# Attention's K tiles roped and normalized on VectorE, Q's and K's transposes copied out by ScalarE, transposes one slot later: a pre-norm transformer layer on eight cores

## Chip, cores and metric

The kernel runs on the 8 cores of one Trainium2 chip. Each core computes one of the 8 sequences of the batch, with all weights; nothing is exchanged between cores. The metric is the device time in microseconds (us) of the slowest core.

## The reference, cut to what matters

Per sequence: S = 2048 tokens, D = 2048, H = 16 heads of DK = 128, latent size DL = 512, rope on the first 64 features of a head, feed-forward size 8192.

```python
ln = (x - mean) / sqrt(var + 1e-5)
q = rmsnorm(ln @ wq) * q_norm_w                      # per head, then rope on q[..., :64]
latent = ln @ w_kv_down
v = latent @ wv
k = rmsnorm(concat(rope(latent @ w_k_rope), latent @ w_k_nope)) * k_norm_w
attn = softmax(causal(q @ k.T / sqrt(128)))
x = x + (attn @ v) @ wo
ln = layernorm(x)
h = round(ln @ W1.T / 0.1)                           # clipped to 16 bits
out = x + gelu(h * 0.1) @ W2.T
```

## The kernel before

Each engine has its own program, and semaphores order them. Heads are taken in 4 groups g of 4 heads (512 columns), tokens in 16 chunks of 128.

*Start and filling stage.* For each of the 16 chunks, VectorE (DVE) takes statistics of x (`stats`), GpSimd (POOL) takes the power -0.5 (`ln_pow`), DVE the shift (`shift`), ScalarE (ACT) applies it (`apply`, L1075), TensorE (PE) transposes (`ln_t`, L1171 and L1177), and ACT and DVE copy the two halves out of PSUM (L1102, `ln_copy` L784). Then PE makes the chunk's latents (L, L1197), group 0's Q tile (L1204), and K and V tiles from the latents (L1225, L1231). The first four chunks go quarter by quarter of the weights, as these land; PE transposes chunk 4 ahead of the third quarter (`if p == 2: ln_t(4)`). SP loads x chunks: chunk 4 after the last quarter of wkv has landed, chunk 5 after the second of wqa, chunk 6 after the fourth (`d_q0[3]`). Slots of this stage have the numbers -15 to -1.

*Attention.* Slots 0 to 287 take four (head, 256 queries, 128 keys) tiles each. PE's order in slot n, with a = n - 2:

```python
if live and kind_of(a) == "B": weigh(2 * a)
score(n)                                   # 4 matmuls into a pair of banks
for j in range(max(len(evs), len(ps))):    # evs: transposes of the slot, ps: pieces of projections
    if j < len(evs): trans(*evs[j])
    if j < len(ps): piece(*ps[j])
if live and kind_of(a) != "B": weigh(2 * a)
weigh(2 * a + 1)                           # probabilities times V
```

ACT takes exponential n (L1132) and then evacuates Q and K tiles that ended in slot n. DVE's slot is, in this order: `av_out` of a unit that ended (L892, L896), `mask(n - 1)` (L905), V copies (L856), norms, copies of the slot's transposes (`t_out`), reductions (`reduce_rope`), and an `av_out` of kind C. While group g is attended, group g + 1's Q, K and V tiles are projected in pieces of four matmuls, as `plan()` lays out: mostly Q in the first two thirds of the 72 slots, mostly K and V with one tile in nearly every slot in the last third, where the units (2qq + 2 key tiles) are also shortest.

*A Q or K tile's way.* PE's piece ends in slot s; ACT writes its square (`sqf`, L1093, one buffer) and the tile in bf16 (`tok`, L1097, four buffers, tile m in m % 4; tile m waits for the transpose of m - 4). DVE in slot s + 1 reduces (L820) and adds epsilon (L822); POOL takes the power (`root`, L667). Rope and norm stand where `ON_DVE` says: all Q tiles and three K tiles of group 0 on DVE (rope L834 to L838, norm L845 and L847, in slot s + 2), the other 61 K tiles on POOL (rope L656 to L661, norm L673 and L675). Then PE transposes the four heads into bank 7 (`trans`, L1256) in slot `TSLOT`, which is s + 3 for Q and s + 4 for K, and DVE copies them to qT or kT with the norm's weight as scale (L868, L872). Bank 7 holds one transpose: `trans` j waits until copy j - 1 is done (`s_TE`). Transposes of attention's output (L1261, copies L877 and L881) and of the later layer norm (L1267) use the same bank and the same order, `TSEQ`.

*After attention.* Output projection, second layer norm, and the feed-forward part in 4 blocks of 512 tokens (L1433 and L1461) with weights from a ring. POOL issues the casts of these weights to bf16 (`cast`, L615) during attention.

Of the kernel before, what the change touches and what calls it, by code (L numbers as in the profile page):

```python
# [222 lines left out]
V_LATE = [e for e in range(len(PROJ)) if PROJ[e][0] == "V" and PROJ[e][3] >= 0]  # L223
VIDX = {e: i for i, e in enumerate(V_EARLY)}
VIDX.update({e: i for i, e in enumerate(V_LATE)})
ON_DVE = [PROJ[e][0] == "Q" or (PROJ[e][1] == 0 and PROJ[e][2] in (10, 12, 14)) for e in NT]
RANK = []
_c = {True: 0, False: 0}
for _m in range(len(NT)):
# [3 lines left out]
for _m, _e in enumerate(NT):  # L233
    _k, _g, _t, _s = PROJ[_e]
    if _s == -15:
        RED_LATE.append(_m)
        TSLOT[_m] = -14 if _t < 2 else -13
        continue
    RED.setdefault(_s + 1, []).append(_m)
    if _s < 0:  # L240
        TSLOT[_m] = {13: -2, 14: -1, 15: 1}.get(_t, _s + 1) if _k == "K" else _s + 1
    else:
        NORM.setdefault(_s + 2 if ON_DVE[_m] else _s + 1, []).append(_m)
        TSLOT[_m] = _s + (3 if _k == "Q" else 4)


W_END = {i: PROJ[EIDX["W", 3, 4 * i + 3]][3] for i in range(NWT // 4)}
# [15 lines left out]
T_AT = {}  # L263
for _s, _o, _k, _a, _b in TSEQ:
    T_AT.setdefault(_s, []).append((_k, _a, _b))


def t_of(kind, g, t):
# [67 lines left out]
def build_nc():  # L336
# [98 lines left out]
    def view(ap, off, dims):  # L435
        return bass.AP(ap.tensor, ap.offset + off, [[ap.ap[0][0], 128]] + dims)
# [11 lines left out]
    with contextlib.ExitStack() as stk:  # L448
# [81 lines left out]
        def sync_prog(sy):  # L530
# [12 lines left out]
            for c in range(4, 16):  # L543
                if c == 4:
                    sy.wait_ge(d_kv[3], 16)
                if c == 5:
                    sy.wait_ge(d_q0[1], 16)
                if c == 6:
                    sy.wait_ge(d_q0[3], 16)
                sy.wait_ge(s_ln, XPREV[c] + 1)  # L550
                load_x(c)

# [54 lines left out]
        def gpsimd_prog(g):  # L607
# [38 lines left out]
            ln_pow(3)  # L646
            g.memset(vt[:, :, :, 128:129], 1.0).then_inc(s_cst, 1)

            def key_rope(m):
                b = tok[m % 4]  # L650
                tc = PROJ[NT[m]][2]
                xv = view(b, 0, [[128, 4], [16, 2], [1, 16]])
                g.wait_ge(s_tk, m + 1)
                if RANK[m] >= 1:
                    g.wait_ge(s_ng, RANK[m])
                g.tensor_tensor(gt1, xv, view(ck, tc * 16, [[0, 4], [0, 2], [1, 16]]), OP.mult)  # L656
                g.tensor_tensor(gt2, xv, view(sk, tc * 16, [[0, 4], [0, 2], [1, 16]]), OP.mult
                                ).then_inc(s_g1, 1)
                g.wait_ge(s_g1, RANK[m] + 1)
                g.tensor_tensor(gt1[:, :, 0, :], gt1[:, :, 0, :], gt2[:, :, 1, :], OP.add)  # L660
                g.tensor_tensor(gt1[:, :, 1, :], gt1[:, :, 1, :], gt2[:, :, 0, :], OP.subtract  # L661
                                ).then_inc(s_g2, 1)
# [3 lines left out]
                g.wait_ge(s_red, m + 1)  # L666
                g.tensor_tensor(rs[m % 4], se[m % 4], half, OP.pow).then_inc(s_rs, 1)  # L667

            def key_norm(m):
                b = tok[m % 4]  # L670
                g.wait_ge(s_rs, m + 1)
                g.wait_ge(s_g2, RANK[m] + 1)
                g.tensor_tensor(b[:, :, 0:32], view(gt1, 0, [[32, 4], [1, 32]]),  # L673
                                view(rs[m % 4], 0, [[1, 4], [0, 32]]), OP.mult)
                g.tensor_tensor(b[:, :, 32:128], b[:, :, 32:128],  # L675
                                view(rs[m % 4], 0, [[1, 4], [0, 96]]), OP.mult
                                ).then_inc(s_ng, 1)
# [2 lines left out]
            g.memset(qwc[0:32, :], 1.0).then_inc(s_cst, 1)  # L680
            g.wait_ge(s_bnd, 1)
            g.tensor_tensor(brt, bnd, posh, OP.pow).then_inc(s_brt, 1)
            for k in range(4, 7):
                ln_pow(k)
            for m in RED_LATE:
                root(m)
            for s in range(-14, END):
                c = s - P0
                for m in RED.get(s, []):
                    if not ON_DVE[m]:  # L690
                        key_rope(m)
                    root(m)
                    if not ON_DVE[m]:
                        key_norm(m)
                if 0 <= c + 3 < 16:
                    ln_pow(c + 3)
                if s == -4:
# [44 lines left out]
        def vector_prog(v):  # L742
# [115 lines left out]

            def t_out(kind, a, b):
                j = TIDX[kind, a, b]  # L860
                v.wait_ge(s_T, j + 1)
                if kind == "m":
                    pk, q, tc, slot = PROJ[NT[a]]
# [81 lines left out]
            stats(5)  # L945
            shift(5)
            ln_copy(4)
            stats(6)
            v.wait_ge(s_cst, 3)
            for j in range(4):  # L950
                if j == 2:
                    ln_copy(5)
                    t_out(*T_AT[-14][0])
                if j == 3:
                    shift(6)
                    t_out(*T_AT[-14][1])
                reduce_rope(RED_LATE[j])
                norm(RED_LATE[j])
            stats(7)
            for s in range(-13, 0):  # L960
                c = s - P0
                if c + 2 < 16:
                    shift(c + 2)
                evs = T_AT.get(s, [])
                red = RED.get(s, [])
# [10 lines left out]
                if c + 1 < 16:  # L976
                    ln_copy(c + 1)
                for kind, a, b in evs[:1]:
                    t_out(kind, a, b)
# [7 lines left out]
                for kind, a, b in evs[1:]:  # L987
                    t_out(kind, a, b)

            for n in range(0, END):  # L990
# [75 lines left out]
        def scalar_prog(s):  # L1066
# [11 lines left out]
            def evac(e):  # L1078
# [10 lines left out]
                else:  # L1089
# [5 lines left out]
                    if m >= 4:  # L1095
                        s.wait_ge(s_T, TIDX["m", m - 4, 0] + 1)
                    s.activation(view(tok[m % 4], 0, [[1, 512]]), bank[BANK[e]], AF.Copy  # L1097
                                 ).then_inc(s_tk, 1)

            def first_half(k):  # L1100
# [14 lines left out]
            for e in ENDED[-15][4:]:  # L1115
                evac(e)
            for c in range(4, 18):
                for j, e in enumerate(ENDED.get(c + P0, [])):
                    evac(e)
                    if j == 0 and c + 1 < 16:  # L1120
                        first_half(c + 1)
                        if c + 2 < 16:
                            apply(c + 2)

            s.wait_ge(s_nb, 1)
            for n in range(0, END):
                if n < NSLOT:
                    lo, hi = exp_span(n)
                    s.wait_ge(s_S, n + 1)
                    if n >= 3:  # L1130
                        s.wait_ge(s_av, 2 * (n - 3) + 2)
                    s.activation(pt[n % 3][:, lo:hi], pair[n % 2][:, lo:hi], AF.Exp, bias=nb,  # L1132
                                 scale=ROOT_DK).then_inc(s_exp, 1)
                for e in ENDED.get(n, []):
                    if PROJ[e][0] in "QK":
                        evac(e)
# [28 lines left out]
        def tensor_prog(t):  # L1165
# [178 lines left out]
                    if p == 3:  # L1344
                        mm.then_inc(s_pj, 1)
            for p in range(4):
                if p == 2:
                    ln_t(4)
                t.wait_ge(d_q0[p], 16)
                for c in range(4):  # L1350
# [182 lines left out]
```

## Time and profile before

| what | value |
|---|---|
| median of 3 runs (range) | 2834.56 us (2832.78 to 2924.06) |
| the profiled execution's own time | 2833.17 us |
| its span, first to last instruction, slowest core | 2831.6 us |
| spans of the 8 cores | 2824.2 to 2831.6 us |
| mean granted TensorE clock of the cores | 0.994 to 0.997 |
| busy: PE, DVE, ACT, POOL | 2719.0, 952.8, 698.5, 409.6 us |

The rows below are of the slowest core. Busy time of an engine is that of its instructions; for PE and its weight loads (PEld) ends are modelled. Idle time is put down to the semaphore event that ended it ("<-"). PEclk is the granted clock as a share of 2.4 GHz.

### The profile page before, as it was taken

The page shows a single profiled execution, that of the slowest core. Times are in us where ns is not written, and L with a number is a line of the kernel's source. Part 1 is how long each engine was busy: PE and PEld are TensorE (multiplying, and loading weights), DVE is VectorE, ACT ScalarE, POOL GpSimd, SP SyncE. Part 2 cuts the span into 40 slices and gives each one's busy share as a digit, 9 for nine tenths or more (in the row PEclk, how much of TensorE's full clock was granted, in tenths as well). Part 3 has the DMA queues.
Part 4 walks back from the last instruction along what each step waited for, and adds up shares of the span by engine and source line. Part 5 has one row for each costly group of instructions (what it writes and reads, how often), then busy time and mean ns, then how long its engine had stood idle before and what let it go on. Part 6 is the DMA issues. An engine that isn't in the chain of part 4 may idle for free.

```text
span 2831.6 us, 45836 instructions; the slowest of 8 cores (2824.2 to 2831.6 us)
## 1 busy us (share of the span) xinstructions
PE 2719.0 (96%) x16095; PEld 1417.9 (50%) x16384; DVE 952.8 (34%) x2217; ACT 698.5 (25%) x885; POOL 409.6 (14%) x711
## 2 busy tenths in 40 slices
PE   6889999898899999999999999999999999999999
PEld 4656656565665444444444444444444444444444
DVE  4765665656545543330002331001332001332000
ACT  3546656566653112110001110000111000111000
POOL 1455564735400000000000000000000000000000
PEclk9999999999999999999999999999999999999999
DMA  9138976876986729975655445655445665445562
GB/s 225 61 76 112 106 105 98 113 113 105 151 161 160 214 111 238 227 199 179 185 180 170 150 151 184 196 184 170 150 155 165 200 187 177 150 155 165 182 197 89
DMA packets 114619, 445.63 MB, mean 157 GB/s; under 512 B 13792, under 2 KB 20192, under 8 KB 106208
## 3 DMA queue, kind: packets, MB, share of 16 engines
q1 hardware_dynamic: 90432, 335.72, 38.0%
q0 software_dynamic: 14752, 90.19, 22.5%
q10 hardware_dynamic: 9216, 16.78, 1.8%
q8 instruction: 141, 2.31, 0.3%
q14 instruction: 78, 0.64, 0.1%
HBM read 499.25 MB, written 100.66 MB: 212 GB/s over the span
## 4 chain that ended last, share of the span: by engine, by line
PE 88%; POOL 3%; issue 3%; DVE 2%; DMA 2%; DVEq 1%; ACT 1%; POOLq 0%; SPq 0%; ACTq 0%
PE b L1461 16%; PE sp L1461 16%; PE b L1433 16%; PE sp L1433 16%; PE b L1204 6%; PE sp L1413 5%; PE b L1328 3%; PE sp L1299 3%; PE b L1241 2%; POOL rs L667 2%; DMA wqa<-wqp 1%; PE b L1231 1%; PE b L1256 1%; DVEq L821 1%; PE b L1225 1%
## 5 line engine op out<-in xcount | busy, mean ns | idle before, releaser
L1145 ACT ACTIVATE act<-t 128x512 bf16<-128x512 f32 x256 | 161.1, 629 | 1382.2 <-DVE t L1046 1382.2
L1461 PE MATMUL b<-wr,act 128*128 128x512 bf16 x2008 | 441.2, 379 | 2.1
L1461 PE MATMUL sp<-wr,act 128*128 128x512 bf16 x2008 | 441.2, 379 | 2.1
L1433 PE MATMUL sp<-ln2T,wr 128*128 128x512 bf16 x2006 | 440.3, 379 | 2.2
L1433 PE MATMUL b<-ln2T,wr 128*128 128x512 bf16 x2006 | 440.1, 379 | 2.2
L1132 ACT ACTIVATE pt<-sp,nb 128x1024 bf16<-128x1024 f32 (+2 forms) x288 | 306.6, 1068 | 223.6 <-PE sp L1299 205.1
L1461 PEld LDWEIGHTS b<-wr,act 128*128 128x128 bf16 x2048 | 200.4, 98 | 241.6
L1461 PEld LDWEIGHTS sp<-wr,act 128*128 128x128 bf16 x2048 | 200.4, 98 | 241.6
L1433 PEld LDWEIGHTS b<-ln2T,wr 128*128 128x128 bf16 x2048 | 200.4, 98 | 241.6
L1433 PEld LDWEIGHTS sp<-ln2T,wr 128*128 128x128 bf16 x2048 | 200.3, 98 | 241.4
L1328 PE MATMUL b<-vt,pt 128*128 128x129 bf16 x2176 | 174.0, 221 | 12.1 <-DVE avt L896 11.0
L1328 PEld LDWEIGHTS b<-vt,pt 128*128 128x128 bf16 x2176 | 146.9, 98 | 76.7 <-issue 19.2
L1041 DVE TENSOR_SCALAR t<-b 128x512 f32<-128x512 f32 x128 | 88.5, 692 | 278.3 <-PE b L1433 278.3
L1041 DVE TENSOR_SCALAR t<-sp 128x512 f32<-128x512 f32 x128 | 88.5, 692 | 275.7 <-PE sp L1433 275.7
L667 POOL TENSOR_TENSOR rs<-se,half 128x4 f32<-128x4 f32 x128 | 140.2, 1095 | 253.2 <-DVE se L822 253.2
L1063 DVE TENSOR_TENSOR xr<-sp,xr 128x512 f32<-128x512 f32 x32 | 22.1, 692 | 418.9 <-PE sp L1461 418.9
L1063 DVE TENSOR_TENSOR xr<-b,xr 128x512 f32<-128x512 f32 x32 | 22.1, 692 | 418.8 <-PE b L1461 418.8
L1204 PE MATMUL b<-wqa,lb 128*128 128x512 bf16 x599 | 151.2, 384 | 4.0 <-DVE vt L856 1.8
L1046 DVE TENSOR_SCALAR t<-t 128x512 f32<-128x512 f32 x256 | 109.5, 428 | 42.9 <-issue 42.7
L1299 PE MATMUL sp<-qT,kT 128*128 128x256 bf16 x768 | 120.2, 274 | 0.0
L820 DVE TENSOR_REDUCE ss<-sqf 128x4 f32<-128x512 f32 x128 | 86.7, 678 | 18.7 <-ACT sqf L1093 18.4
L1413 PE MATMUL sp<-lb,qT 128*128 128x512 bf16 x385 | 89.3, 379 | 0.6
(154 smaller groups left out, 2241.7 us busy)
## 6 DMA issues: line engine op xcount, KB each, us to landing
wr<-w1b SPq DMA_DIRECT2D x256, 512.0 KB, 4.0
wr<-w2b SPq DMA_DIRECT2D x256, 512.0 KB, 4.3
w1b<-w1p POOLq DMA_DIRECT2D x64, 512.0 KB, 11.7
w2b<-w2p POOLq DMA_DIRECT2D x64, 512.0 KB, 9.2
xa<-x SPq DMA_DIRECT2D x16, 1024.0 KB, 8.4
xd<-x SPq DMA_DIRECT2D x16, 1024.0 KB, 7.6
x2s<-xd SPq DMA_DIRECT2D x16, 1024.0 KB, 5.1
xr<-x2s SPq DMA_DIRECT2D x64, 256.0 KB, 4.7
```

The lines of the kernel that those rows point to most:

```text
L667: g.tensor_tensor(rs[m % 4], se[m % 4], half, OP.pow).then_inc(s_rs, 1)
L820: v.tensor_reduce(ss[m % 4], sqf, axis=AX, op=OP.add).then_inc(s_sq, 1)
L1041: v.tensor_scalar(t1[k % 2], bank[4 * (tb % 2) + fc % 4], M32, -M32, OP.add, OP.add).then_inc(s_f1a, 1)
L1046: v.tensor_scalar(t2[k % 2], t1[k % 2], 32767.0, -32768.0, OP.min, OP.max).then_inc(s_f1b, 1)
L1132: s.activation(pt[n % 3][:, lo:hi], pair[n % 2][:, lo:hi], AF.Exp, bias=nb, scale=ROOT_DK).then_inc(s_exp, 1)
L1145: s.activation(act[:, fc, :], t2[fc % 2], AF.Gelu_apprx_tanh, scale=0.1).then_inc(s_gel, 1)
L1204: return t.matmul(bank[BANK[e]], lb[:, tc, dc, :], (wqb if g == 1 else wqa)[:, dc, :], start=(dc == 0), stop=(dc == 15))
L1299: mm = t.matmul(o[:, p * 256:p * 256 + 256], key, q_block(4 * g + hh, 2 * qq, 2), start=True, stop=True)
L1328: mm = t.matmul(bank[4][:, qc * 129:qc * 129 + 129], pt[n % 3][:, at:at + 128], vt[:, kt, hh, :], start=(first and qc == qcs[0]), stop=(fi ...
L1413: mm = t.matmul(bank[wi % 4], q_block(h, c, 1), wo_of(dq, h), start=(h == 0), stop=(h == 15))
L1433: mm = t.matmul(bank[4 * (tb % 2) + fc % 4], wt[:, dc * 128:(dc + 1) * 128], ln2T[:, dc, (3 - tb) * 512:(4 - tb) * 512], start=(dc == 0), ...
L1461: return t.matmul(bank[b0 + tcl], act[:, fc, tcl * 128:(tcl + 1) * 128], wt[:, fs * 512:(fs + 1) * 512], start=(fc == 0), stop=(fc == 63))
```

## The change

Six edits. (1) `ON_DVE`: K tiles of groups 1 to 3 go to DVE, Q tiles 1 and 3 of group 0 to POOL; `key_rope` and `key_norm` become `pool_rope` and `pool_norm`, which take Q's tables too. (2) `TSLOT`: in attention a Q or K tile is transposed one slot later, where the tile four places on ends late enough to leave its buffer and K isn't needed sooner; K tiles 13 and 14 of group 0 one slot later too. (3) Copies of Q and K transposes from slot 4 on move from DVE (`t_out`) to ACT (`head_out`), between exponential n and the slot's evacuations. (4) DVE's order before slot -13 is written out anew: Q tiles 0 and 1 go ahead of `stats(6)`, copies of transposes ahead of `stats(7)` and `shift(7)`; POOL's order follows. (5) x chunk 6 is loaded after wqa's third quarter, and `ln_t(4)` moves from the third quarter to the fourth. (6) ACT computes an exponential of `posh`, which nothing reads after, at c = 16, ahead of slot -2's evacuations.

```diff
-ON_DVE = [PROJ[e][0] == "Q" or (PROJ[e][1] == 0 and PROJ[e][2] in (10, 12, 14)) for e in NT]
+ON_DVE = [(PROJ[e][0] == "Q" and not (PROJ[e][1] == 0 and PROJ[e][2] in (1, 3))) or
+          (PROJ[e][0] == "K" and (PROJ[e][1] > 0 or PROJ[e][2] in (10, 12, 14))) for e in NT]
...
-        TSLOT[_m] = {13: -2, 14: -1, 15: 1}.get(_t, _s + 1) if _k == "K" else _s + 1
+        TSLOT[_m] = {13: -1, 14: 0, 15: 1}.get(_t, _s + 1) if _k == "K" else _s + 1
...
         TSLOT[_m] = _s + (3 if _k == "Q" else 4)
+        _next = PROJ[NT[_m + 4]][3] if _m + 4 < len(NT) else NSLOT
+        if _next >= TSLOT[_m] + 2 and (_k == "Q" or FIRST_S[_g, _t] >= TSLOT[_m] + 2):
+            TSLOT[_m] += 1
...
+def on_act(kind, a):
+    return kind == "m" and TSLOT[a] >= 4
...
                 if c == 6:
-                    sy.wait_ge(d_q0[3], 16)
+                    sy.wait_ge(d_q0[2], 16)
...
-            for k in range(4, 7):
-                ln_pow(k)
-            for m in RED_LATE:
+            ln_pow(4)
+            ln_pow(5)
+            for j, m in enumerate(RED_LATE):
+                if not ON_DVE[m]:
+                    pool_rope(m)
                 root(m)
-            for s in range(-14, END):
+                if not ON_DVE[m]:
+                    pool_norm(m)
+                if j == 1:
+                    ln_pow(6)
+            ln_pow(7)
+            for s in range(-13, END):
...
             def t_out(kind, a, b):
                 j = TIDX[kind, a, b]
+                if on_act(kind, a):
+                    return
...
-            stats(6)
-            v.wait_ge(s_cst, 3)
-            for j in range(4):
-                if j == 2:
-                    ln_copy(5)
-                    t_out(*T_AT[-14][0])
-                if j == 3:
-                    shift(6)
-                    t_out(*T_AT[-14][1])
-                reduce_rope(RED_LATE[j])
-                norm(RED_LATE[j])
+            v.wait_ge(s_cst, 3)
...
+            early(0)
+            early(1)
+            ln_copy(5)
+            t_out(*T_AT[-14][0])
+            stats(6)
+            early(2)
+            t_out(*T_AT[-14][1])
+            shift(6)
+            early(3)
+            ln_copy(6)
+            t_out(*T_AT[-13][0])
             stats(7)
+            t_out(*T_AT[-13][1])
+            shift(7)
...
+            def head_out(m):
+                kind, q, tc, slot = PROJ[NT[m]]
+                s.wait_ge(s_T, TIDX["m", m, 0] + 1)
+                src = view(bankh[7], 0, [[128, 4], [1, 128]])
+                if kind == "Q":
...
+                    s.activation(dst, src, AF.Identity, scale=qwc).then_inc(s_TE, 1)
+                else:
+                    if q >= 1:
+                        s.wait_ge(s_S, LAST_S[q - 1, tc] + 1)
+                    s.activation(kT[:, :, tc * 128:(tc + 1) * 128], src, AF.Identity,
+                                 scale=kwc
+                                 ).then_inc(s_TE, 1)
...
             for c in range(4, 18):
+                if c == 16:
+                    s.wait_ge(s_nb, 1)
+                    s.activation(posh, posh, AF.Exp)
...
+                for kind, a, b in T_AT.get(n, []):
+                    if on_act(kind, a):
+                        head_out(a)
                 for e in ENDED.get(n, []):
...
-                if p == 2:
+                if p == 3:
                     ln_t(4)
```

## Rows read from the trace of the kernel before

**Rows 1.** Windows: length, busy time (count) by engine, clock, DMA share, GB/s.
```profile
62.35:95.67 33.32, 23.90 (x233) 15.72 (x234) 24.98 (x69) 13.66 (x19) 11.20 (x15) 0.89 0.42 140
221.00:885.00 664.00, 611.45 (x5342) 407.91 (x5433) 390.19 (x1108) 408.04 (x484) 299.45 (x504) 0.99 0.83 122
885.00:2832.00 1947.00, 1931.35 (x8973) 886.14 (x9153) 422.51 (x749) 188.26 (x270) 18.18 (x34) 1.00 0.57 174
...
210.95:217.78 6.83, 3.74 (x13) 1.79 (x15) 4.79 (x12) 3.62 (x7) 5.33 (x9) 0.50 0.00 1
```
The engines stand in the order PE, PEld, DVE, ACT, POOL, here and in rows 8.

**Rows 2.** Waits of PE, 221 to 885 us: total us, times, longest.
```profile
PE b L1328 <- DVE avt L896: 8.7, 13, 1.4
PE b L1256 <- POOL tok L675: 8.0, 9, 2.0
PE b L1256 <- DVE tok L847: 6.4, 10, 1.1
...
PE b L1261 <- DVE kT L872: 3.5, 7, 1.6
PE b L1256 <- DVE qT L877: 2.6, 6, 0.9
```

**Rows 3.** Timeline, 30 to 101 us: start, us, what [idle before <-releaser].
```profile
54.56 0.61 PE L1171 MATMUL sp<-ident,lna 128*128 128x128 bf16 x8 [1.72 <-ACT lna L1075]
...
69.03 0.38 PE L1256 MATMUL b<-ident,tok 128*128 128x128 bf16 x4 [2.04 <-DVE tok L847]
...
88.77 0.48 DVE L868 TENSOR_SCALAR qT<-b,qwc 128x512 bf16<-128x512 bf16 x1
...
89.51 0.58 PE L1256 MATMUL b<-ident,tok 128*128 128x128 bf16 x4 [4.83 <-DVE qT L868]
```

**Rows 4.** Chain that ended last, its start: start, us, what.
```profile
15.92 38.60 DMA wqa<-wqp
54.63 7.85 DMA xa<-x
```

**Rows 5.** Timeline, 196 to 222 us.
```profile
213.82 0.59 PE L1256 MATMUL b<-ident,tok 128*128 128x128 bf16 x4 [3.28 <-POOL tok L675]
...
218.91 0.82 POOL L675 TENSOR_TENSOR tok<-tok,rs 128x384 bf16<-128x384 bf16 x1
```

**Rows 6.** Timeline, 430 to 450 us: a Q tile on DVE, an exponential, an `avt`.
```profile
437.34 0.68 DVE L820 TENSOR_REDUCE ss<-sqf 128x4 f32<-128x512 f32 x1
...
437.93 1.11 ACT L1132 ACTIVATE pt<-sp,nb 128x1024 bf16<-128x1024 f32 x1 [1.07 <-PE sp L1299]
...
438.21 0.29 DVE L834 TENSOR_TENSOR rt<-tok,cq 128x128 f32<-128x128 bf16 x1
...
439.06 0.28 DVE L905 TENSOR_TENSOR pt<-pt,tri 128x256 bf16<-128x256 bf16 x1
...
439.76 0.29 DVE L845 TENSOR_TENSOR tok<-rt,rs 128x128 bf16<-128x128 f32 x1 [0.42 <-POOL rs L667]
...
440.44 0.16 DVE L892 RECIPROCAL rl<-b 128x2 f32<-128x2 f32 x1
...
440.68 0.42 DVE L896 TENSOR_TENSOR avt<-b,rl 128x256 bf16<-128x256 f32 x1
```

**Rows 7.** Timeline, 546 to 572 us: a V copy and an output copy.
```profile
552.33 0.68 DVE L856 CAST vt<-b 128x512 bf16<-128x512 f32 x1
...
552.93 0.41 DVE L877 COPY qT<-b 128x512 bf16<-128x512 bf16 x1
```

**Rows 8.** Windows of three blocks of slots, columns as in rows 1.
```profile
362.40:383.60 21.20, 19.34 (x181) 13.08 (x183) 16.98 (x47) 15.14 (x22) 18.46 (x36) 1.00 0.78 109
...
533.50:559.30 25.80, 21.29 (x199) 14.33 (x199) 18.77 (x50) 17.04 (x23) 18.25 (x36) 1.00 1.06 118
...
714.70:737.90 23.20, 21.29 (x199) 14.36 (x201) 18.42 (x50) 17.05 (x23) 16.96 (x34) 1.00 1.12 171
```

**Rows 9.** Line L847, its instructions: ns least/median/most, first and last start.
```profile
L847 DVE TENSOR_TENSOR tok<-tok,rs x67: 545/553/901, 68.3 to 689.1; 128x384 bf16<-128x384 bf16 x67
```

**Rows 10.** Groups by form: busy us, mean ns, idle before.
```profile
L1097 ACT ACTIVATE tok<-b 128x512 bf16<-128x512 f32 x114 | 67.8, 594 | 0.0
```

More of the change, by code:

```diff
@@ L647, in gpsimd_prog, with pool_rope @@
             g.memset(vt[:, :, :, 128:129], 1.0).then_inc(s_cst, 1)
-            def key_rope(m):
+            def pool_rope(m):
                 b = tok[m % 4]
-                tc = PROJ[NT[m]][2]
+                kind, q, tc, slot = PROJ[NT[m]]
                 xv = view(b, 0, [[128, 4], [16, 2], [1, 16]])
+                if kind == "Q":
+                    ct = view(cq, tc * 32, [[0, 4], [16, 2], [1, 16]])
+                    st = view(sq, tc * 32, [[0, 4], [16, 2], [1, 16]])
+                else:
+                    ct = view(ck, tc * 16, [[0, 4], [0, 2], [1, 16]])
+                    st = view(sk, tc * 16, [[0, 4], [0, 2], [1, 16]])
                 g.wait_ge(s_tk, m + 1)
@@ L655, in key_rope @@
                     g.wait_ge(s_ng, RANK[m])
-                g.tensor_tensor(gt1, xv, view(ck, tc * 16, [[0, 4], [0, 2], [1, 16]]), OP.mult)
-                g.tensor_tensor(gt2, xv, view(sk, tc * 16, [[0, 4], [0, 2], [1, 16]]), OP.mult
-                                ).then_inc(s_g1, 1)
+                g.tensor_tensor(gt1, xv, ct, OP.mult)
+                g.tensor_tensor(gt2, xv, st, OP.mult).then_inc(s_g1, 1)
                 g.wait_ge(s_g1, RANK[m] + 1)
@@ L667, in root, with pool_norm @@
                 g.tensor_tensor(rs[m % 4], se[m % 4], half, OP.pow).then_inc(s_rs, 1)
-            def key_norm(m):
+            def pool_norm(m):
                 b = tok[m % 4]
@@ L690, in gpsimd_prog @@
                     if not ON_DVE[m]:
-                        key_rope(m)
+                        pool_rope(m)
                     root(m)
                     if not ON_DVE[m]:
-                        key_norm(m)
+                        pool_norm(m)
                 if 0 <= c + 3 < 16:
@@ L947, in vector_prog, with early @@
             ln_copy(4)
-            stats(6)
-            v.wait_ge(s_cst, 3)
-            for j in range(4):
-                if j == 2:
-                    ln_copy(5)
-                    t_out(*T_AT[-14][0])
-                if j == 3:
-                    shift(6)
-                    t_out(*T_AT[-14][1])
-                reduce_rope(RED_LATE[j])
-                norm(RED_LATE[j])
+            v.wait_ge(s_cst, 3)
+            def early(j):
+                reduce_rope(RED_LATE[j])
+                if ON_DVE[RED_LATE[j]]:
+                    norm(RED_LATE[j])
+            early(0)
+            early(1)
+            ln_copy(5)
+            t_out(*T_AT[-14][0])
+            stats(6)
+            early(2)
[4 more added lines that the diff above has]
+            t_out(*T_AT[-13][0])
             stats(7)
+            t_out(*T_AT[-13][1])
+            shift(7)
             for s in range(-13, 0):
                 c = s - P0
-                if c + 2 < 16:
+                if 7 < c + 2 < 16:
                     shift(c + 2)
                 evs = T_AT.get(s, [])
+                if s == -13:
+                    evs = evs[2:]
                 red = RED.get(s, [])
@@ L975, in vector_prog @@
                             norm(m)
-                if c + 1 < 16:
+                if 6 < c + 1 < 16:
                     ln_copy(c + 1)
-                for kind, a, b in evs[:1]:
-                    t_out(kind, a, b)
+                if s > -13:
+                    for kind, a, b in evs[:1]:
+                        t_out(kind, a, b)
                 if late:
@@ L986, in vector_prog @@
                     stats(c + 3)
-                for kind, a, b in evs[1:]:
+                for kind, a, b in evs[(0 if s == -13 else 1):]:
                     t_out(kind, a, b)
@@ L1098, in evac @@
                                  ).then_inc(s_tk, 1)
+            def head_out(m):
+                kind, q, tc, slot = PROJ[NT[m]]
+                s.wait_ge(s_T, TIDX["m", m, 0] + 1)
+                src = view(bankh[7], 0, [[128, 4], [1, 128]])
+                if kind == "Q":
+                    dst = qT[:, 4 * q:4 * q + 4, tc * 128:(tc + 1) * 128] if q < 3 else \
+                        view(lb, tc * 2048, [[128, 4], [1, 128]])
+                    s.activation(dst, src, AF.Identity, scale=qwc).then_inc(s_TE, 1)
+                else:
+                    if q >= 1:
[3 more added lines that the diff above has]
+                                 ).then_inc(s_TE, 1)
             def first_half(k):
@@ L1123, in scalar_prog @@
                             apply(c + 2)
-            s.wait_ge(s_nb, 1)
             for n in range(0, END):
```

## The prediction

> **What bounds the kernel now.** I read the stretches first [rows 1]. From 885 us to the end (the last output projection and the whole feed-forward part) PE is busy 1931 of 1947 us, and the change touches none of it. In attention, 221 to 885 us, PE is busy 611 of 664 us. The rest is 52.6 us, and no edit can give back more than that there. In the first filling stretch, 62.35 to 95.67 us, PE is busy 23.9 of 33.3 us at a mean clock of 0.89. Even if every one of these holes closed, that would be about 62 us, and the change addresses only some of them.
>
> Then PE's waits in attention [rows 2]: transposes of Q and K tiles (L1256) wait 8.0 us for POOL's norm of K, 6.4 us for DVE's norm of Q, 2.6 us for DVE's copy of the transpose before; transposes of attention's output (L1261) wait 3.5 us for DVE's K copy. That is 20.5 us. First halves of a unit (L1328) wait 8.7 us for DVE's `avt`. So PE bounds, and what ends its holes is mostly VectorE and GpSimd with small-tile work that arrives late.
>
> **The change part by part.**
>
> *Start (before 96 us).* PE stands 1.72 us before the transposes of chunk 4 (waiting for ScalarE's `lna`), 2.04 us before the first Q transpose, and 4.83 us before the transpose of Q tile 3, because DVE copies Q tile 2 only at 88.77, after statistics, shift and reductions queued ahead of it [rows 3]. The x chunk 6 is issued at 54.63, on the landing of wqa's last quarter [rows 4]; the change issues it on the third quarter's landing, which I put some 5 us earlier (four quarters in 38.6 us, one after the other at the end), and DVE's Q0 reduction no longer sits behind its statistics. `ln_t(4)` moves behind the third quarter, when `lna` is there: 1.7 us gone. Q0's norm is ready before PE asks: 2.0 gone. Q2's copy goes ahead of stats(7): most of the 4.8 gone. Q tiles 1 and 3 put rope and norm on POOL, idle here, and take two times some 1.5 us off DVE. What is late next: Q4's reduction and norm come after shift(7), and K0's reduction behind them. Adding DVE's durations from 60.8 on I get Q4's norm some 3 us after PE wants it and K0's (POOL) some 2 us. So about 11 us of waits (8.6 of them in these rows) become about 5, a gain of 6 us. Lower end 3 (DVE's queue remains the chain), upper 10: the clock was granted at half for part of this stretch (0.89 in the mean over 33 us is 3.7 us lost [rows 1]) and may come back.
>
> *Passage to attention.* PE waits 3.28 us at 213.82 for POOL's K tile 13; K13's and K14's transposes move one slot back, so this wait loses its place. But K tile 15's norm on POOL starts its last instruction at 218.91 and lasts 0.82 us, and its transpose in slot 1 follows [rows 5]; PE, earlier by 3 us, would wait there. I take 2 us of the 3.3. The dummy Exp puts ScalarE's table load, which stands before the first exponential now, in an earlier idle time of ScalarE. Worth 0 to 1 us, for the first exponential is needed only by score 2; I count 0. The clock stands at 0.50 from 210.95 to 217.78 [rows 1], half of 6.8 us; I count none of it back. The early issue of chunk 6 crosses wqa's last quarter: cost 0 to 3 us, taken 0, as PE asks for that quarter only after the third one's matmuls.
>
> *VectorE in attention.* 48 K tiles (g from 1 to 3) add rope and norm. From starts in a row for one tile on DVE [rows 6]: reduction to the end of rope 437.34 to 439.06, 1.72 us; norm 439.76 to 440.44, 0.68 us. Rope itself starts at 438.21, so it is 0.85 us. Each K tile so adds 0.85 + 0.68 = 1.5 us, 73 us for 48. Off DVE go 96 copies of Q and K transposes of about 0.4 us (a copy of the same size occupies it 0.41 [rows 7]), 39 us, and DVE's standing before them. Net 34 us over a span where DVE is busy 390 of 664 us. In the Q stretches that lies beside PE. It does not where K tiles come in nearly every other slot with short units. By the plan's slots (slot n begins with exponential n) slots 62 to 71 now take 21.2 us, with PE busy 19.3 and DVE 17.0; slots 133 to 143 take 25.8 and 205 to 215 take 23.2 [rows 8]. After the change the first of these has for DVE 8 `avt` with their reciprocals at 0.6 (440.44 to 441.10, the next starting a little before the end), 9 masks at 0.28, 6 reductions with rope at 1.72, 5 norms at 0.68 [rows 6], 4 V copies at 0.68, 4 output copies at 0.41 [rows 7]: 4.8 + 2.5 + 10.3 + 3.4 + 2.7 + 1.6 = 25.3 us. The same sum for before (6 reductions at 0.87, 4 copies at 0.4) gives 18.4 where the trace has 17.0 busy, a ratio of 0.92, which makes 23.4 of 25.3. I take the middle, 24.3, and for the other two (10 masks, 5 V copies: 26.3 and 24.3) 25.3 each. 24.3 + 25.3 + 25.3 = 74.9 against 70.2 now: plus 4.7 us, between 0 and 14 (contended durations, and DVE standing at each norm). Nothing hides this: `av_out` is first in DVE's slot, the next unit's first half on PE waits for it, and a K tile's 1.7 us stand in front of it.
>
> DVE's 384-element norm (L847) takes 545 ns at the least and 901 at the most [rows 9], the long ones beside POOL's rope instructions. The Trainium skill (SBUF — State Buffer, "SBUF: two separate sides") says that VectorE and GpSimd share one port pair as an exclusive lock, taken also by a VectorE instruction with two SBUF inputs against a GpSimd one that reads SBUF. By that rule K's rope leaving POOL gives DVE its short durations, and the three blocks would cost the lower sums, some 2 us less than I take; by the mean of all instances they cost 2 us more. The trace agrees with the rule in the spread, not in a price per tile.
>
> *ScalarE in attention.* It takes 96 copies of 128x512 from the transposes' bank. None such is in the trace; the nearest is its copy of 128x512 f32, 594 ns [rows 10], 57 us in all. ScalarE is busy 408 of 664 us and mostly waits for scores, so as a share it is hidden. In order it is not: the copy stands behind slot n's exponential. In 21 slots another transpose follows a Q's or K's in the same slot, and waits for the copy. PE comes there 1.2 us after its scores (transpose 0.38 and four matmuls 0.86), ScalarE's copy ends about 0.15 + 1.03 + 0.60 + 0.1 = 1.9 us after them (exponential starts 437.93 and lasts 1.11 [rows 6]). That is 0.65 us each. Six lie in the blocks that DVE bounds anyway, 15 are left: plus 10 us, between 0 (if the scores' tail covers it) and 25 (ScalarE a whole evacuation late).
>
> *Later transposes.* 93 of 96 move one slot, about 2.3 us: the 17.0 us of L1256 waits go, as the norm then has a slot more, and the 3.5 of L1261 become the ones just priced. Some 4 us of the 20.5 lie in the three blocks and are in their sum already: minus 16.5. The 8.7 us for `avt` I leave.
>
> Sum: start -6, passage -2, waits -16.5, ScalarE +10, blocks +4.7, and +1 for DVE's standing at norms before new units: -8.8 us. The profiled execution has a span of 2831.6 and 1.6 us around it, 2833.2; less 8.8 is 2824.4. That execution is 1.4 us under the median of 2834.6, within the spread of ordinary runs. Forecast: 2824 us, 0.4% under the median; a measurement of this kernel tells about 2% from no change.
>
> **Rivals.**
> *DVE becomes the bound where K tiles are dense (slower).* For: the three blocks are at 80% DVE already [rows 8], and each K tile puts 1.5 us more between an `avt` and the next. Against: POOL's contention goes. Decides when DVE's work per block exceeds the block's time by more than 3 us. With the long sums (blocks +14), 3 us in each of the three stretches ahead of them (+9) and a start that gains only 4: -16.5 + 10 + 14 + 9 - 4 - 2 = +10, 2844 us.
> *Nearly all waits go.* ScalarE's copies hide (0), blocks +0, start -10, passage -3, waits -16.5: -30, 2804 us. For: ScalarE idles often. Against: the 0.65 us follow from the order of issue.
> *ScalarE's queue.* Each of the 21 waits costs 1.9 us instead of 0.65: +19 over the forecast, 2843 us. Against: evacuations end well before the scores.
> *The waits only move.* PE's earlier arrival is eaten at the next `avt` or score; only start and passage stay gained beside +4.7 of blocks: 2829 us, inside the forecast's own range.
>
> **How the numbers follow.** Forecast, with the last rival in it (2814 to 2834): 0.55. Dense K tiles 0.20, nearly all waits gone 0.17, ScalarE's queue 0.05, else 0.03. The range reaches to both outer rivals: 2804 to 2844. Over 2% faster needs 57 us, more than attention's holes: 0.03. Over 2% slower needs all of DVE's additions on the path: 0.02. Within 2%: 0.95.
>
> **What would show it.** Start: no 4.8 us before a transpose, and the first matmul of chunk 6's latents some 6 us earlier. Attention: POOL rope gone, L1256 waits under 5 us in sum, new waits of L1261 for ScalarE of 0.5 to 0.8 us about 15 times, DVE busy some 25 to 35 us more between first and last exponential, and slots 62 to 71 at 23 us or more. Wrong: L1261 waits nothing for ScalarE; or `avt` waits of L1328 far above 9 us; or a change behind 885 us.

## The result and the profile after

The change made the kernel slower: it took 1.0084 times as long as before, 95% interval 1.0069 to 1.0100. Ratios and medians here leave out a slower state of some executions, in which the cores of one or both dies show a lower clock. The profiled execution has a span of 2856.6 us for 2831.6. Forecast was 2824 us, 0.4% faster, with 2844 as the upper end.

Where the time went is best read from the starts of the exponentials, one for each slot, as medians over the eight cores of each profiled execution. The dense blocks are the three of [rows 8] (slots 62-71, 133-143, 205-215); the middle ones are the eleven or ten slots ahead of each (51-61, 123-132, 194-204).

| us | before | after |
|---|---|---|
| start to first exponential | 220.1 | 216.7 |
| slots 0 to 219 | 529.3 | 556.5 |
| of these, dense blocks | 68.7 | 81.8 |
| middle blocks | 79.4 | 80.4 |
| the rest (Q tiles, group changes) | 380.7 | 394.7 |
| slots 220 to 286 | 132.8 | 132.9 |
| from exponential 287 to the end | 1946.8 | 1947.1 |

All of the loss lies in slots 0 to 219: +27.2 us, of which 13.1 in the dense blocks and 14.0 in the rest. The eight cores of one execution differ: slots 0 to 219 take 523.4 to 531.8 us before and 554.5 to 558.9 after, so a difference of 2 or 3 us between two medians says little there. The dense blocks are steadier: 67.7 to 70.2 us before, 81.8 on every core after.

Waits of PE in the changed kernel, 218 to 909 us (total us, times, longest), which answer to [rows 2]:

```profile
PE b L1383 <- DVE avt L919: 24.9, 28, 2.4
PE b L1316 <- ACT kT L1146: 10.8, 12, 1.5
PE b L1316 <- ACT qT L1142: 5.8, 7, 1.3
PE b L1311 <- DVE qT L900: 3.7, 5, 1.2
PE b L1311 <- ACT kT L1146: 3.5, 3, 1.7
...
PE b L1316 <- ACT lb L1142: 3.4, 4, 1.3
...
PE b L1311 <- POOL tok L689: 0.7, 1, 0.7
```

L1311, L1316 and L1383 are L1256, L1261 and L1328 of before. The 14.4 us for norms [rows 2] have gone but for 0.7. In their place stand 20.0 us (23 times) of the output's transpose for ScalarE's copies, and waits for `avt` have grown from 8.7 to 24.9 us.

Windows of the three dense blocks after (columns as in rows 1), against [rows 8]:

```profile
365.70:391.80 26.10, 20.18 (x183) 12.60 (x182) 21.68 (x73) 17.29 (x25) 7.76 (x9) 1.00 0.73 102
544.00:571.90 27.90, 22.12 (x203) 14.00 (x202) 22.09 (x74) 19.18 (x27) 7.91 (x9) 1.00 1.02 115
730.50:758.20 27.70, 22.09 (x203) 13.98 (x202) 22.07 (x74) 19.18 (x27) 5.75 (x5) 1.00 1.07 164
```

The first block takes 26.1 us with DVE busy 21.7, and in it DVE waits for others only this:

```profile
DVE qT L900 <- PE b L1316: 1.9, 2, 1.6
DVE vt L877 <- PE b L1383: 0.6, 1, 0.6
```

So 26.1 - 2.5 = 23.6 us are DVE's own; its busy time is 21.7, and the rest are gaps of about 0.1 us between small instructions, where its drains stand. DVE's queue is most of the block's length, and its waits for PE are the remainder. The timeline of the block's last slots shows both mechanisms (start, us, what, [idle before <-releaser]):

```profile
382.43 0.29 DVE L855 TENSOR_TENSOR rt<-tok,ck 128x128 f32<-128x128 bf16 x1
...
383.34 0.22 DVE L859 TENSOR_TENSOR rt<-rt,rt 128x64 f32<-128x64 f32 x1
383.48 0.16 DVE L915 RECIPROCAL rl<-b 128x2 f32<-128x2 f32 x1
...
383.71 0.42 DVE L919 TENSOR_TENSOR avt<-b,rl 128x256 bf16<-128x256 f32 x1
...
384.28 0.56 PE L1383 MATMUL b<-vt,pt 128*128 128x129 bf16 x7 [1.15 <-DVE avt L919]
...
388.56 0.91 ACT L1184 ACTIVATE pt<-sp,nb 128x768 bf16<-128x768 f32 x1
...
389.35 0.70 ACT L1146 ACTIVATE kT<-b,kwc 128x512 bf16<-128x512 bf16 x1
...
390.30 0.38 PE L1316 MATMUL b<-ident,avt 128*128 128x128 bf16 x4 [1.47 <-ACT kT L1146]
```

K's rope on DVE stands in front of the `avt` that PE waits for, and K's copy on ScalarE stands behind an exponential while the output's transpose waits for the bank.

### The profile page after: what moved, and what is told of

Same layout as the page of the kernel before. It is cut to its first block, busy times and chain, and to the rows that moved or that the text cites. A ratio compares the mean times of both kernels' runs of the same rounds, so it can differ in the third digit from the quotient of the medians.

```text
span 2856.6 us, 46080 instructions; the slowest of 8 cores (2848.3 to 2856.6 us)
## 1 busy us (share of the span) xinstructions
PE 2738.7 (96%) x16384; PEld 1419.7 (50%) x16384; DVE 965.0 (34%) x2397; ACT 749.7 (26%) x982; POOL 290.7 (10%) x435
## 4 chain that ended last, share of the span: by engine, by line
PE 89%; DVE 3%; issue 3%; DVEq 2%; ACT 2%; POOL 1%; DMA 0%; ACTq 0%; POOLq 0%
PE b L1516 15%; PE sp L1516 15%; PE b L1488 15%; PE sp L1488 15%; PE b L1259 6%; PE sp L1468 5%; PE b L1383 4%; PE sp L1354 3%; PE b L1296 2%; PE b L1252 1%; PE b L1280 1%; PE b L1286 1%; POOL rs L681 1%; PE sp L1252 1%; DVEq L842 1%
## 5 line engine op out<-in xcount | busy, mean ns | idle before, releaser
L1383 PE MATMUL b<-vt,pt 128*128 128x129 bf16 x2176 | 174.8, 221 | 27.8 <-DVE avt L919 27.5
L1383 PEld LDWEIGHTS b<-vt,pt 128*128 128x128 bf16 x2176 | 146.2, 98 | 98.9 <-issue 44.6
```

Of the source, the lines that this page charges most:

```text
L1383: mm = t.matmul(bank[4][:, qc * 129:qc * 129 + 129], pt[n % 3][:, at:at + 128], vt[:, kt, hh, :], start=(first and qc == qcs[0]), stop=(fi ...
```

## The experiments

Each was run beside the kernel before. Measured figures are the ratio with its interval, and from the profiles start to first exponential / slots 0 to 219 / dense blocks / middle blocks / rest. Before is 220.1 / 529.3 / 68.7 / 79.4 / 380.7, after 216.7 / 556.5 / 81.8 / 80.4 / 394.7.

**1. Copies back on VectorE.**

```diff
 def on_act(kind, a):
-    return kind == "m" and TSLOT[a] >= 4
+    return False
```

> The changed kernel with the Q and K transposes copied out by VectorE again; rope and norm of K stay on VectorE, transposes stay late, the new start stays. Two theories for the 28.6 us that attention (first to last exponential, median of the cores) became longer. Theory A, ScalarE's queue: the copies stand behind exponentials, the transpose of attention's output waits for them (23 us of PE waits), and VectorE stands behind that transpose. Then attention falls from 690 to 662-670 us and the time from 2858 to about 2835. Theory B, VectorE's load between one avt and the next: with 39 us more of copies on VectorE attention stays at 685-700 us, the three dense blocks of slots (62-71, 133-143, 205-215) get longer than 26.2, 27.9 and 27.7 us, and the time is 2850 or more.

Measured: 217.2 / 561.9 / 85.9 / 87.0 / 389.5, span 2864.8 us. No interval is on record. Theory A alone fails: without ScalarE's copies slots 0 to 219 take 5.4 us more, in the blocks (+10.7), while the rest gains 5.2. Part of it may be the clock: half clock (TensorE's lower level, 1.2 of 2.4 GHz) was granted for 30.7 us of these slots, median of the cores, against 13.7 in the changed kernel.

**2. K back on GpSimd.**

```diff
-          (PROJ[e][0] == "K" and (PROJ[e][1] > 0 or PROJ[e][2] in (10, 12, 14))) for e in NT]
+          (PROJ[e][0] == "K" and PROJ[e][1] == 0 and PROJ[e][2] in (10, 12, 14)) for e in NT]
```

> The changed kernel with rope and norm of the K tiles of groups 1 to 3 back on GpSimd; copies on ScalarE, late transposes and the new start stay. Theory A (ScalarE's queue): the PE waits of L1316 for ScalarE's copies stay near 20 us, attention 675-685 us, time about 2845-2850. Theory B (VectorE's load): the three dense blocks fall back to about 21, 24 and 23 us, waits for avt from 24.9 to under 10 us, attention 660-668 us, time about 2830.

Measured: 1.0003 (0.9983 to 1.0023); 216.8 / 537.5 / 72.7 / 75.0 / 389.5. The waits for `avt` are 12.5 us, those for ScalarE's copies stay at 22.7 (L1316). K on VectorE costs 19.0 us. Neither theory holds alone: what is left against experiment 4 below is the cost of ScalarE's copies, 6.0 us in the dense blocks, 1.6 in the middle ones and 7.1 in the rest.

**3. The new start alone** (edits of 1, 2 and the late transposes taken away).

> Only the new start (order before slot -13, Q tiles 1 and 3 on GpSimd, x chunk 6 earlier, chunk 4's transposes later, K tiles 13 and 14 one slot later, the early Exp table load); attention as before. Both theories: the first exponential 3.4 us earlier than before, attention 661 us as before, time 2829-2831. If attention is longer than 664 us, a part of the loss comes from the start and neither theory holds alone.

Measured: 1.0003 (0.9985 to 1.0021); 215.9 / 533.8 / 68.3 / 79.4 / 385.2. The first exponential comes 4.2 us earlier and slots 0 to 219 take 4.5 us more, so both theories lack a part that comes with the start. About half of it goes in the first slots: exponential 2 starts 2.0 us earlier than before (220.5 for 222.5).

**4. New start and late transposes.**

> The new start and the late transposes; rope and norm of K on GpSimd and copies on VectorE as before. If the late transposes take away the 17 us that PE waits before Q's and K's transposes, as forecast, attention falls to 645-652 us and the time to 2815-2820. If the waits only move to the next thing that VectorE delivers (avt, its copies), attention is 658-664 us and the time 2827-2831. Under theory A or B alike nothing is lost here.

Measured: 0.9946 (0.9922 to 0.9970), faster than before; 216.7 / 523.4 / 66.7 / 73.4 / 382.4. Late transposes give 10.4 us, not 16.5 and not nothing; waits for `avt` are 15.2 us, for 8.7 before and 11.4 in experiment 3, so part of the gain is lost again there.

Experiments 1, 2 and 4 and the changed kernel cross the two suspects (slots 0 to 219, all with new start and late transposes):

| us | copies on VectorE | copies on ScalarE |
|---|---|---|
| K on GpSimd | 523.4 | 537.5 |
| K on VectorE | 561.9 | 556.5 |

The two costs do not add up: ScalarE's copies cost 14.1 us with K on GpSimd and give back 5.4 with K on VectorE. Experiment 4 had 12.9 us at half clock and experiment 1 had 30.7; these 18 us more are worth at most 9 us of the 38.5 between the two, by estimate, if PE was busy in all of them.

**5. Output transposed first, K on GpSimd, copies on ScalarE.**

```diff
-    TSEQ.append((TSLOT[_m], 0, "m", _m, 0))
+    TSEQ.append((TSLOT[_m], 0 if TSLOT[_m] < 4 else 3, "m", _m, 0))
```

> The kernel with ScalarE's copies and K on GpSimd (attention 669.7 us), with the order of transposes in a slot turned round: attention's output first, Q or K after it. In that order the output's transpose no longer waits for ScalarE's copy behind the exponential. If the 14.4 us that ScalarE's copies cost with K on GpSimd (669.7 against 655.3 with copies on VectorE) come from this order, the L1316 waits for ScalarE vanish (19 us now) and attention is 655-659 us. If they come from ScalarE's added work itself (0.70 us copies ahead of evacuations and the next exponential), attention stays at 666-670 us.

Measured: 0.9972 (0.9961 to 0.9982); 216.6 / 524.2 / 71.0 / 74.4 / 379.1. Turning the order round gives back 13.3 of the 14.1 us that ScalarE's copies cost, and the waits of L1316 for ScalarE (22.7 us) are gone. Whether this order would gain something with all copies on VectorE too, no run shows. Slots 220 to 286 took 136.9 us here for 131.9 in experiment 4, so from first to last exponential it is 660.3, just over the 655 to 659 expected.

**6. The same order in the changed kernel.**

> The changed kernel (K on VectorE, copies on ScalarE) with attention's output transposed first in a slot. With K on GpSimd this order gave 13.3 us in slots 0 to 220 (537.5 to 524.2), 11.6 of it outside the dense and middle blocks and 1.7 in the dense ones. If the two costs add up, the same comes off here: 556.5 to 543-545 us, with the dense blocks still at 79-82 us.

Measured: 1.0061 (1.0042 to 1.0081); 216.0 / 549.5 / 83.8 / 83.5 / 382.7. The rest gains 12.0 us as expected, the blocks lose 5.1: 7.0 in all instead of 12. So the costs do not simply add up. Half clock was granted for 23.2 us of these slots for 13.7 in the changed kernel, which can be some 5 us of it, by estimate.

**7. K's rope later in VectorE's order** (taken out of `reduce_rope`, called at the head of `norm`).

> The changed kernel with the same VectorE work, but K's rope moved from the reduction (end of slot s+1) to just before the norm (slot s+2, behind av_out, mask and V copies). If the 20 us that K on VectorE costs come from the sum of its work in the dense blocks, the blocks stay at 26.2, 27.9, 27.7 us and attention at 688-692 us. If they come from its place (1.7 us of reduction and rope between a unit's end and its av_out), attention falls to 675-682 us and waits for avt from 25 to under 16 us.

Measured: 1.0066 (1.0046 to 1.0086); medians of cores 0 to 3 215.8 / 553.5 / 81.1 / 81.0 / 391.5. Its place is worth 3.0 us at most, 0.7 of it in the dense blocks. There it is VectorE's sum of work that counts, not the place of K's rope in it.

**8. Only K tiles 10 to 15 on VectorE.**

> The changed kernel with only K tiles 10 to 15 of groups 1 to 3 on VectorE (18 of 48) and tiles 0 to 9, which end in slots 52-70, 123-142 and 194-214, on GpSimd. If the loss of K on VectorE (20 us with copies on ScalarE) sits in the dense blocks, these get back to 22.9, 25.0, 24.7 us and attention is about 670 us, as with all K on GpSimd. If it goes by the number of tiles, attention is 677 us (18/48 of 20 on top of 669.7).

Measured: 1.0011 (0.9999 to 1.0023); 216.4 / 538.6 / 72.4 / 74.7 / 391.0. The 18 sparse tiles cost 1.1 us, within the spread of the cores, the 30 others 17.9.

**9. ScalarE copies only where no other transpose follows in the slot** (K on GpSimd).

```diff
-    return kind == "m" and TSLOT[a] >= 4
+    return kind == "m" and TSLOT[a] >= 4 and T_AT[TSLOT[a]][-1][:2] == (kind, a)
```

> New start, late transposes, K on GpSimd, and ScalarE copies only those Q and K transposes behind which no other transpose stands in the slot; the others go to VectorE. If ScalarE's copies cost only by making the next transpose in the slot wait, attention is at most the 655.3 us of all copies on VectorE, perhaps 2-5 us less (VectorE no longer stands at them), and the time 2818-2826. If ScalarE's added work costs by itself, 658-665 us.

Measured: 0.9988 (0.9972 to 1.0003); 216.5 / 527.0 / 70.4 / 73.8 / 382.1. Without waits in the slot ScalarE's copies still cost 3.7 us in the dense blocks (70.4 for 66.7), as in experiment 5. They gain nothing outside.

**10. V copies to ScalarE, in the changed kernel.**

> The changed kernel with attention's V copies (50, of 0.68 us, nearly all in slots 51 to 218) moved from VectorE to ScalarE, behind the next exponential; K stays on VectorE. If the sum of VectorE's work bounds the dense blocks (14 V copies lie there, 9.5 us), these fall from 81.8 us in sum to 73-76 us and slots 0 to 220 from 556.5 to 543-548 us. If it isn't the sum but the chain behind ScalarE's copies, they stay at 80 us or more, and ScalarE's added work shows as new waits.

Measured: 1.0092 (1.0072 to 1.0112); 216.1 / 556.6 / 78.0 / 84.2 / 394.4. The dense blocks fall by 3.8 us, less than the 6 to 9 expected, and the middle ones grow by as much: PE now waits 9.2 us for ScalarE's V copies. The outcome lies between the two expectations; it shows that ScalarE is no free place in these blocks.

**11. Hybrid**: as experiment 5, but VectorE copies K tiles 0 to 9.

> New start, late transposes, K on GpSimd, output transposed first; ScalarE copies all Q tiles and K tiles 10 to 15, VectorE the K tiles 0 to 9 of the dense stretches. ScalarE's copies cost 4.3 us in the dense blocks even in this order (71.0 against 66.7) and gain 3.3 outside (379.1 against 382.4). If both are local, slots 0 to 220 take 519-521 us and the time is 2817-2823. If the order by itself costs VectorE's copies, the dense blocks stay near 70.

Measured: 0.9966 (0.9946 to 0.9986); 217.0 / 520.4 / 65.8 / 72.9 / 381.5. Faster than before, as experiment 4 is; their intervals overlap. The dense blocks are at 65.8, so their cost in experiment 5 came from ScalarE's copies there and not from the order.

**12. Late transposes alone**, on the kernel before.

> The kernel before with attention's late transposes alone, old start. The late transposes gave 10.4 us in slots 0 to 220 beside the new start (533.8 to 523.4). Alone they should give the same: 518-520 us from 529.3, less if the 4.5 us that slots 0 to 220 lost with the new start only moved there from before the first exponential. Time 2822-2825. The new start is then worth what the kernel with both (0.9946 of before) has more, 0 to 3 us.

Measured: 0.9977 (0.9966 to 0.9989); 220.7 / 519.3 / 65.8 / 72.9 / 380.2. Late transposes give 10.0 us without the new start. In both pairs (this one against 4, before against 3) the new start brings the first exponential 4.0 and 4.2 us forward and adds 4.1 and 4.5 us behind it. By the profiles it is so worth nothing (median spans of the cores 2818.6 us here and 2818.7 in experiment 4); the ratios differ by 0.3%, and their intervals just overlap.

**13 and 14. A dose of VectorE time whose results nothing uses**, in the kernel of experiment 4. Behind the reduction of K tiles with the condition `< 10` (13) or `>= 10` (14), results unused:

```diff
+                    for _ in range(2):
+                        v.tensor_tensor(rt1, view(cq, ...), view(ck, ...), OP.mult)
+                        v.tensor_tensor(rt2, view(cq, ...), view(sk, ...), OP.mult)
+                        v.drain()
+                        v.tensor_tensor(rt1[:, :, 0, :], rt1[:, :, 0, :], rt2[:, :, 1, :], OP.add)
+                        v.tensor_tensor(rt1[:, :, 1, :], rt1[:, :, 1, :], rt2[:, :, 0, :],
+                                        OP.subtract)
+                        v.drain()
```

> New start, late transposes, K on GpSimd, copies on VectorE, and behind the reduction of each of the 30 K tiles 0 to 9 of groups 1 to 3 VectorE does rope's instructions twice on tables (about 1.7 us that nothing waits for, against 1.53 us of rope and norm). If K on VectorE costs by VectorE's time, this costs what moving K cost with copies on VectorE, nearly all of it in the dense and middle blocks: 66.7 to 82-87 us and 73.4 to 80-87 us. If it costs by the way through VectorE's norm, the blocks grow by less than 6 us together.

> The same dose at the 18 K tiles 10 to 15 of groups 1 to 3, which lie in the stretches of Q tiles. If VectorE's time is hidden there, slots 0 to 220 stay within 3 us of 523.4; if every microsecond of VectorE costs PE something wherever it is, they grow by 10 us or more.

The dose took 2.29 us in the mean, not 1.7 (median 2.13, longest 2.85). Measured dense: 1.0221 (1.0205 to 1.0237); 217.3 / 594.5 / 102.8 / 98.8 / 394.0. 30 doses, 69 us, cost 71 us. Both blocks are far over the 82 to 87 and 80 to 87 expected, and over what K itself cost. Part of it is the clock: half clock was granted for 59 us of slots 0 to 219, against 13 us in experiment 4, at most 23 us of the 71 by estimate. Its window of 360 to 400 us shows it, with DVE busy 32 of 40 us and PE 28:

```profile
360.00:400.00 40.00, 28.24 (x225) 18.05 (x226) 32.05 (x103) 19.20 (x25) 24.59 (x46) 0.87 0.49 67
```

and the largest of PE's waits is again for VectorE's `avt`:

```profile
PE b L1395 <- DVE avt L931: 44.7, 31, 3.0
```

Measured sparse: 1.0029 (1.0017 to 1.0042); 217.1 / 540.5 / 65.6 / 74.1 / 400.5. 18 doses, 40 us, cost 17.1 us, all in the rest; waits for `avt` are 31.2 us for 15.2. So VectorE's time by itself, without the norm's chain, is enough to lengthen the kernel, and a piece of 2.2 us isn't hidden even in the Q stretches. It doesn't price K: the 18 sparse K tiles of experiment 8 cost 1.1 us, with ScalarE's copies, and the same places cost 17.1 with the dose. K comes in two shorter pieces (0.85 and 0.68 us), takes GpSimd's rope away, and there the copies were off VectorE; which of these makes the difference stays open.

**15. stats(7) ahead of chunk 6's copy**, on the hybrid.

```diff
             early(3)
+            stats(7)
             ln_copy(6)
             t_out(*T_AT[-13][0])
-            stats(7)
```

> The hybrid (Q tiles and sparse K tiles copied by ScalarE, dense ones by VectorE, output transposed first, K on GpSimd) with stats(7) ahead of chunk 6's copy in the new start. VectorE stood 5.06 us before that copy and then did stats(7), and Q tile 4's norm came 4.2 us late for PE. If that order is why the start gained half of the forecast, the first exponential comes 2-4 us earlier (213-215 us for 217.0) and the time is about 2814-2820; if VectorE's sum of work is the chain, nothing changes (217).

Measured: 0.9962 (0.9949 to 0.9976); 215.5 / 523.1 / 65.8 / 72.9 / 383.8. The first exponential comes 1.5 us earlier, of the 2 to 4 expected, and slots 0 to 219 take 2.7 us more than in experiment 11 (520.4). The time is the same as there (0.9966): this gain too is not kept.

## Why the prediction was wrong, step by step

*The bound.* That PE bounds attention and nothing behind it changes held: 1946.8 against 1947.1 us behind exponential 287, 132.8 against 132.9 in slots 220 to 286.

The forecast's terms beside the measured ones, from the differences of the medians from one kernel to the next (before, experiment 3, 4, 2, changed kernel):

| us | forecast | measured |
|---|---|---|
| start and passage | -8 | -4.2 ahead of the first exponential, +4.5 behind it |
| late transposes, outside the dense blocks | -16.5 | -8.8 |
| ScalarE's copies, outside the dense blocks | +10 | +8.7 |
| K on VectorE, outside the dense blocks | +1 | +10.6 |
| dense blocks, all edits | +4.7 | +13.1 |

The 13.1 are 9.1 for K, 6.0 for ScalarE's copies, -1.6 for late transposes and -0.4 for the start. That the measured terms add up to the 24 us of loss follows from how they are taken; in another order of the edits K would have 38.5.

*K on VectorE: the step that failed.* It was put as 4.7 us in three blocks and 1 us for standing at norms, with "in the Q stretches that lies beside PE". Measured are 19.0 us with copies on ScalarE and 38.5 with copies on VectorE (the two columns of the experiments' table). Against the kernel without it, the dense blocks grew by 9.1 (72.7 to 81.8), the middle ones by 5.4, the rest by 5.2. Two things were mis-sized. First, the blocks were priced at 24.3, 25.3 and 25.3 us as if VectorE ran through. Measured are 26.1, 27.9 and 27.7 us, of which VectorE stood waiting 2.5, 3.9 and 3.7; its own time was 23.6, 24.0 and 24.0, under the price. (The count by slots was a little high: 8 `avt` and 6 ropes in the first block, where 7 and 5 ran.) What failed is that its waits were put at nothing, although they do not go away when it has more to do. In medians over the cores, own time and waits of the three blocks are 57.7 and 11.0 us before, 56.3 and 10.4 in experiment 4, 71.7 and 10.1 in the changed kernel, 76.8 and 9.0 in experiment 1, 90.4 and 12.4 in experiment 13. Only with ScalarE's copies and K on GpSimd (experiment 2) are they 53.8 and 19.8; there more work filled some of the waits, and K cost 9.1 us for 17.9 of own time. Second, the ten slots ahead of each block, where tiles are nearly as dense, were left at no cost, and so were the Q stretches.

*ScalarE's copies: right mechanism, right outside the dense blocks.* 15 waits of 0.65 us were forecast, 10 us, with the six in the dense blocks at nothing. Measured are 14.1 us with K on GpSimd, 6.0 of them in the dense blocks, and 23 waits of 0.87 us in the mean in the changed kernel. The copy takes 0.69 us instead of the 0.594 of [rows 10]. That most of it hangs on the order is shown by experiment 5, and by 6 for the rest outside the blocks. Experiment 9 shows 4 us in the dense blocks without such a wait, which the prediction didn't have.

*Late transposes: right sign, under two thirds of the size.* 16.5 us were forecast, 10.0 and 10.4 measured. The waits of L1256 for norms did go (0.7 us left in the changed kernel, 2.5 in experiment 4), but waits for `avt` went from 8.7 to 15.0 in experiment 12 and from 11.4 (experiment 3) to 15.2 in experiment 4. "The 8.7 us for `avt` I leave" was wrong: an earlier PE arrives earlier at them. The rival "the waits only move" had about a third of this term right.

*Start and passage: 8 us forecast, none kept.* The first exponential came 3.4 us earlier, and experiments 3, 4 and 12 show that the following slots take it back. Of the 4.83 us before a transpose, 4.21 stayed, at the next tile: in the changed kernel

```profile
80.95 0.69 DVE L805 COPY lb<-sp 128x1024 bf16<-128x1024 bf16 x1 [5.06 <-PE sp L1232]
...
81.95 2.46 DVE L787 BATCH_NORM_STATS2 bn<-xa 128x6 f32<-128x512 f32 x4
...
86.17 0.69 DVE L841 TENSOR_REDUCE ss<-sqf 128x4 f32<-128x512 f32 x1
...
88.89 0.78 DVE L868 TENSOR_TENSOR tok<-tok,rs 128x384 bf16<-128x384 bf16 x1
...
89.81 0.48 PE L1311 MATMUL b<-ident,tok 128*128 128x128 bf16 x3 [4.21 <-DVE tok L868]
```

DVE stands 5.06 us at chunk 6's copy, which PE can't have ready, with statistics queued behind it, and Q4's norm ends only after 89 us. The prediction summed DVE's durations there as if it ran through. Of the gain at the first exponential, 2.2 us are lost again by exponential 2, which starts at 221.3 us for 222.5 before (medians). In the changed kernel PE waits that long in all before the transposes of slots 0 and 1, K tiles 14 and 15:

```profile
218.61 0.38 PE L1311 MATMUL b<-ident,tok 128*128 128x128 bf16 x4 [1.53 <-DVE kT L895]
...
220.99 0.38 PE L1311 MATMUL b<-ident,tok 128*128 128x128 bf16 x4 [0.69 <-POOL tok L689]
```

The prediction saw such a wait at K tile 15, and put 1.3 us for it. What takes back the other 2 us in slots 2 to 219 stays open; it is no more than the cores differ by.

*The rivals.* The slower rival had the place right (dense K tiles) and its price short: 2844 us for 10 us over before, against 25.0 in the profiled spans. It counted 14 us in the blocks and 9 ahead of them, which was close (13.1 in the blocks, K 5.4 ahead of them), but kept 16.5 us for late transposes and 6 for start and passage. The stretches outside, where K took 5.2 us more, were in no rival.

*The port.* VectorE's norm of 384 elements averaged 665 ns before (L847, 67 instances) and 579 after (L868, 113). Before, 28 of the 31 that ran beside GpSimd's rope or norm took 776 to 901 ns, and 34 of the 36 others 550 to 559; after, only 15 ran beside one. The Trainium skill (SBUF — State Buffer, "SBUF: two separate sides") has VectorE, with two SBUF inputs, and GpSimd, where it reads SBUF, take a shared pair of ports as an exclusive lock; the trace agrees with it in these two groups. In the mean it is 0.09 us a tile; what that is worth in the kernel's time, no run isolates.

## What to carry to other kernels

Price work that moves to an in-order engine in the densest stretches, as the engine's own time there plus the waits that it has there now: own time rose from 57.7 to 71.7 us in the three blocks, and the waits stayed near 10. A share of 59% busy over the whole stage said nothing about blocks at 80%. Where one engine's copy frees a shared bank, look at what is queued ahead of the copy on its engine and what follows on the bank in the same slot: turning two transposes round was worth 13 us with K on GpSimd and 7 with K on VectorE. When several edits are made at once, cross them; here one of them gained 10 us and was buried under two that cost 33 together, and these two did not add up.

The kernel with new start and late transposes alone (0.9946, 0.9922 to 0.9970) is faster than before and than the changed kernel; the two hybrids with ScalarE's copies (0.9966 and 0.9962) lie within its interval.

## What the runs showed that was not expected

Independent VectorE work of 69 us, spread over 30 places of 2.3 us, lengthened the kernel by 71 us although VectorE was busy for only 334 of the 523 us of slots 0 to 219 without it. Of these slots 59 us had the lower of TensorE's two clock levels (1.2 of 2.4 GHz) granted, where 13 did without the dose, after stretches in which PE had waited: in the 10 us ahead of 6.8 us at half clock from 407.4 us on, PE had stood 5.3 us (core 0). And 40 us at sparse places still cost 17. So VectorE's idle time was no reserve here for pieces of 2.2 us put between two results that PE waits for.
